# Inverse blocks kept in HBM by groups of four tiles, first loads moved, and a TensorE loop over tiles 1 to 14

**Profile.** One profiled execution on the slowest core, in us unless ns is written; L12 is line 12 of the kernel. 1 busy time (PEld: TensorE's weight loads), 2 busy tenths in 40 slices (PEclk: granted clock), 3 DMA queues, 4 the chain that ended last, 5 costly groups with the idle time before them and its releaser, 6 DMA issues. The chain is left out here.

```text
span 450.3 us, 19804 instructions
## 1 busy us (share of the span) xinstructions
PE 339.6 (75%) x8080; PEld 279.6 (62%) x8080; DVE 272.2 (60%) x656; ACT 182.2 (40%) x442; POOL 250.6 (56%) x369
## 2 busy tenths in 40 slices
PE   0879987534876899799762811699999999999940
PEld 0558765423765777677542611489897888978830
DVE  5779888912123566467656779355676656666540
ACT  3567664632233684787632700123122232222400
POOL 3021398735975799755604500718677777766451
PEclk9989998665556999899955555599999999999985
DMA  7015445654837478887601330334556655665430
GB/s 227 1 54 182 134 151 152 198 149 125 229 84 173 126 200 234 245 259 231 194 7 32 112 144 1 97 114 55 129 139 146 150 111 125 150 151 132 82 36 9
DMA packets 54191, 59.31 MB, mean 132 GB/s; under 512 B 22207, under 2 KB 48349, under 8 KB 53871
## 3 DMA queue, kind: packets, MB, share of 16 engines
q1 hardware_dynamic: 43249, 36.61, 26.9%
q0 software_dynamic: 10288, 20.06, 20.4%
q10 hardware_dynamic: 592, 1.77, 1.3%
HBM read 30.05 MB, written 16.45 MB: 103 GB/s over the span
## 5 line engine op out<-in xcount | busy, mean ns | idle before, releaser
L1723 POOL DMA_INDIRECT out<-yo,give x39 | 66.2, 1697 | 43.0 <-DMA out<-yo,give 24.0
L1707 POOL DMA_INDIRECT row<-d_x,take x39 | 39.2, 1006 | 35.8 <-POOLq L1268 24.2
L1583 PE MATMUL ps<-xs,w_up 128*128 128x256 f16 x384 | 56.8, 277 | 2.1 <-ACT hw L1653 1.6
L1642 ACT ACTIVATE xb<-xs 64x256 f16<-64x256 f16 (+1 forms) x23 | 8.8, 384 | 102.2 <-DVE xs L1664 102.2
L850 POOL TENSOR_SCALAR kx<-kvt,cst 128x192 f32<-128x192 f32 x32 | 32.7, 1033 | 28.0 <-PE ps L1137 16.0
L1583 PEld LDWEIGHTS ps<-xs,w_up 128*128 x384 | 37.3, 98 | 11.0 <-issue 3.9
L1692 DVE TENSOR_TENSOR hl<-hw,hh 128x512 f16<-128x512 f32 (+1 forms) x69 | 42.8, 620 | 2.4
L1700 DVE TENSOR_SCALAR yo<-ps,slot_gate 128x192 f32<-128x192 f32 x39 | 14.8, 414 | 38.9 <-PE ps L1607 38.9
L1653 ACT ACTIVATE hw<-ps 128x512 f32<-128x512 f32 (+1 forms) x69 | 31.4, 515 | 5.3 <-PE ps L1583 5.3
L1607 PE MATMUL ps<-pjh,hh 128*128 x192 | 31.7, 247 | 0.0
L1607 PE MATMUL ps<-pjh,hl 128*128 x192 | 31.5, 246 | 0.0
(11 more groups left out here) (251 smaller groups left out, 945.7 us busy)
## 6 DMA issues: line engine op xcount, KB each, us to landing
own_up<-w_up SPq DMA_DIRECT2D x28, 192.0 KB
pjs<-wproj POOLq DMA_DIRECT2D x7, 576.0 KB, 7.4
d_kv<-kvw SPq DMA_DIRECT2D x8, 384.0 KB, 4.0
d_pt<-w_up SPq DMA_DIRECT2D x16, 192.0 KB, 2.0
kvt<-d_kv SPq DMA_DIRECT2D x16, 192.0 KB, 4.3
pt<-d_pt SPq DMA_DIRECT2D x16, 192.0 KB, 3.9
x_sb<-wfc POOLq DMA_DIRECT2D x8, 384.0 KB, 5.2
fcs<-wfc POOLq DMA_DIRECT2D x6, 384.0 KB
```

The source lines that it names most:

```text
L1583: last = nc.tensor.matmul(ps[:, NP * u + m // 2, (m % 2) * n:(m % 2 + 1) * n], w[k][:, m * 128:(m + 1) * 128], x, start=(k == 0), stop=(k ...
L1707: nc.gpsimd.indirect_dma_start(row[s % RB][:, half, :], None, d_x.rearrange("p t c -> (p t) c"), bass.IndirectOffsetOnAxis(ap=take[:, at:a ...
L1723: nc.gpsimd.indirect_dma_start(out, bass.IndirectOffsetOnAxis(ap=give[:, at:at + 1], axis=0), yo[s % YB][:, half, :], None, compute_op=ALU ...
```

**Old kernel.**

| | before |
|---|---|
| median of 3 runs | 455.25 us (450.58 to 456.19) |
| profiled execution: time, span of the trace | 452.09 us, 450.3 us |
| busy share of TensorE, VectorE, ScalarE, GpSimd | 75%, 60%, 40%, 56% |
| last DMA issue of the first block, first matmul of the scan | 104.43 us, 106.28 us |
| first and last state product of the scan (line 1127) | 111.74 us, 222.39 us |
| last VectorE operation of the scan's block | 240.62 us |
| granted TensorE clock, 112 to 133 us | 0.50 |
| granted clock, 133 to 140, 140 to 147, 147 to 182 us | 0.74, 0.56, 1.00 |
| granted clock, 182 to 189, 189 to 224 us | 0.76, 1.00 |
| an undisturbed tile of the scan at clock 1.00 (152.94 to 158.77 us) | 5.83 us |

**Computes.**

```python
def step(S, inp):                       # one chunk of 16 tokens, per image and head
    kk = jnp.einsum('bhid,bhjd->bhij', ki, ki)
    T = eye + jnp.where(strict, bi[..., :, None] * kk, 0.0)
    rhs = bi[..., None] * (vi - jnp.einsum('bhcd,bhde->bhce', ki, S))
    U = jax.scipy.linalg.solve_triangular(T, rhs, lower=True)
    qk = jnp.einsum('bhid,bhjd->bhij', qi, ki)
    O = jnp.einsum('bhcd,bhde->bhce', qi, S) + jnp.einsum('bhij,bhje->bhie', jnp.where(incl, qk, 0.0), U)
    S_new = S + jnp.einsum('bhcd,bhce->bhde', ki, U)
    return (S_new, O)
...
x = x + _L0_conv_ref(_ln_c(x), ...)     # q, k, v, beta; the scan over 16 chunks; the projection Wo
t = t + _L0_ffn_ref(_ln_t(t), ...)      # 8 experts, gelu, 2 per token
```

**Patch.** The inverses of a group of four tiles are stored to HBM (a new tensor, four DMAs for each group), and each tile's inverse is loaded from there with one DMA, where there were four copies. The loads for tiles 0 and 1 of the scan are issued together at b = 7; at b = 5 stands the store of the first group. A tile's inverse is loaded three tiles ahead, not four. GpSimd issues the loads of experts 2 to 7 one tile earlier, and its eliminations are spread over the tiles anew. Three conversions of weights at the scan's end change places. TensorE's loop runs over tiles 1 to 14 in pairs, so that one tile is written out ahead of it and one behind it.

```diff
@@ -46,7 +46,7 @@
 QT, HS = 4, 4
 LP = 128 // HS
 INVERSE = {2: (0, 3), 3: (3, 8), 4: (8, 13), 5: (13, 20), 6: (20, 25), 7: (25, 30)}
-LATER = {0: (30, 34), 1: (34, 37), 2: (37, 40), 3: (40, 44), 4: (44, 49), 5: (49, 51), 6: (51, 55), 7: (55, 57), 8: (57, 60)}
+LATER = {0: (30, 34), 1: (34, 37), 2: (37, 40), 3: (40, 44), 4: (44, 47), 5: (47, 51), 6: (51, 53), 7: (53, 58), 8: (58, 60)}
 LH = H // HS
 ONE = 1
 WSCALE = 64.0
@@ -89,6 +89,7 @@
         d_n = dram("d_n", (NT, TP, C))
         d_pt = dram("d_pt", (NT, TP, 2 * C))
         d_q = dram("d_q", (NT, TP, C))
+        d_m = dram("d_m", (NT, TP, C))
 
         d_x = dram("d_x", (TP, NT, 2 * C), f16)
         d_b = dram("d_b", (2, E * (HID + C)), f16)
@@ -163,7 +164,7 @@
                              for n in ("ld_kv", "ld_q", "ld_p"))
         ld_m = [ctx.enter_context(nc.semaphore(f"ld_m{v}")) for v in range(RING)]
         end_n, end_p = (ctx.enter_context(nc.semaphore(n)) for n in ("end_n", "end_p"))
-        ln_ld, inverted = ([ctx.enter_context(nc.semaphore(f"{n}{q}")) for q in range(QT)] for n in ("ln_ld", "inverted"))
+        ln_ld, inverted, st_m = ([ctx.enter_context(nc.semaphore(f"{n}{q}")) for q in range(QT)] for n in ("ln_ld", "inverted", "st_m"))
 
         lanes_in = [half[:, first:last, :].rearrange("p e n -> p (e n)")[:, 0:4 * LH * CH * CH].bitcast(f32)
                     .rearrange("p (q i h j) -> p q i h j", q=2, i=CH, h=LH)
@@ -178,13 +179,18 @@
                               d_n[4 * q:4 * q + 4, :, :].rearrange("t (c i) w -> (t c) i w", i=CH)
                               [:, :, g * LH * CH:(g + 1) * LH * CH]).then_inc(ln_ld[q], 16)
 
+        def store_inverse(eng, q):
+
+            eng.wait_ge(inverted[q], 2 * (CH - 1))
+            for g in range(HS):
+                eng.dma_start(d_m[4 * q:4 * q + 4, :, :].rearrange("t (c i) w -> (t c) i w", i=CH)
+                              [:, :, g * LH * CH:(g + 1) * LH * CH],
+                              lane_m[q][LP * g:LP * g + LP, :, :, :].rearrange("p i h j -> p i (h j)")).then_inc(st_m[q], 16)
+
         def load_inverse(eng, c):
 
-            at = c % (NT // QT) * B
-            for g in range(HS):
-                eng.dma_start(mtc[c % RING][:, g * LH:(g + 1) * LH, :].rearrange("p h j -> p (h j)"),
-                              lane_m[c // (NT // QT)][LP * g + at:LP * g + at + B, :, :, :]
-                              .rearrange("p i h j -> p i (h j)")).then_inc(ld_m[c % RING], 16)
+            eng.wait_ge(st_m[c // QT], 16 * HS)
+            eng.dma_start(mtc[c % RING][:, :, :].rearrange("p h j -> p (h j)"), d_m[c, :, :]).then_inc(ld_m[c % RING], 16)
 
         def load_kv(eng, c):
             eng.dma_start(kvt[c % DEEP][:, :, :].rearrange("p h d -> p (h d)"), d_kv[c, :, :]).then_inc(ld_kv[c % DEEP], 16)
@@ -343,16 +349,13 @@
                         if b + 1 < B:
                             store_kvq(b + 1)
                         if b == 5:
+                            store_inverse(sp, 0)
+                        if b == 7:
                             for c in range(DEEP):
+                                load_inverse(sp, c)
                                 load_kv(sp, c)
                                 load_q(sp, c)
                                 load_p(sp, c)
-                        if b == 6:
-                            sp.wait_ge(inverted[0], 2 * (CH - 1))
-                            load_inverse(sp, 0)
-                            load_inverse(sp, 1)
-                        if b == 7:
-                            load_inverse(sp, 2)
                         store_scores(b, 1)
                     sp.wait_ge(s_wo, 16)
                     for u in range(3):
@@ -822,6 +825,8 @@
                         sp.wait_ge(qx_done, c - DEEP + 1)
                         load_q(sp, c)
 
+                    store_inverse(sp, 1)
+                    inverse_in(2)
                     kv_q_in(2)
                     inverse_in(3)
                     for c in range(NC - 2):
@@ -834,10 +839,10 @@
                             sp.wait_ge(end_p, 32)
                         sp.wait_ge(o_done, c + 1)
                         load_p(sp, c + 2)
-                        if c + 4 < NC:
-                            if c + 4 in (2 * QT, 3 * QT):
-                                sp.wait_ge(inverted[(c + 4) // QT], 2 * (CH - 1))
-                            inverse_in(c + 4)
+                        if c and c + 3 < NC:
+                            inverse_in(c + 3)
+                        if c in (4, 8):
+                            store_inverse(sp, c // QT + 1)
                         if c == 1:
                             sp.wait_ge(end_n, 32)
                             load_lanes(sp, QT - 1)
@@ -860,8 +865,8 @@
                         spread(kx[u], kvt[v][:, :, 0:D], kx_done)
                         if c == 0:
                             expert_in(pool, 0)
-                        elif c % 2 == 1 and c >= 5:
-                            expert_in(pool, (c - 1) // 2)
+                        elif c % 2 == 0 and c >= 4:
+                            expert_in(pool, c // 2)
                         for at in range(*LATER.get(c, (0, 0))):
                             eliminate(nc.gpsimd, pool, at)
 
@@ -891,14 +896,14 @@
                     def spread_m(c):
 
                         u, v = c % 2, c % RING
-                        dve.wait_ge(ld_m[v], 16 * HS * (c // RING + 1))
+                        dve.wait_ge(ld_m[v], 16 * (c // RING + 1))
                         if c >= 2:
                             dve.wait_ge(wy_done, c - 1)
                         nc.vector.tensor_tensor(
                             mb[u][:, :, :, :], mtc[v][:, :, :].unsqueeze(2).broadcast_to([128, H, 2, CH]),
                             bp[:, c, :, :].unsqueeze(3).broadcast_to([128, H, 2, CH]), ALU.mult).then_inc(mb_done, 1)
 
-                    def expert_low(i):
+                    def expert_low(i, lo=0, hi=2):
 
                         e, w = i // 2, i // 2 % 2
                         if i == 0:
@@ -910,10 +915,12 @@
                                                            ALU.mult, ALU.subtract).then_inc(fs_lo, 1)
                         else:
                             dve.wait_ge(fs_hi, 4 * e + 4)
-                            nc.vector.scalar_tensor_tensor(w_up[4][0:64, e, :], fcs[w][0:64, HID:2 * HID], WSCALE,
-                                                           w_up[1][0:64, e, :], ALU.mult, ALU.subtract).then_inc(fs_lo, 1)
-                            nc.vector.scalar_tensor_tensor(pjl[:, e, :], pjs[w][:, :], WSCALE, pjh[:, e, :],
-                                                           ALU.mult, ALU.subtract).then_inc(fs_lo, 1)
+                            if lo == 0:
+                                nc.vector.scalar_tensor_tensor(w_up[4][0:64, e, :], fcs[w][0:64, HID:2 * HID], WSCALE,
+                                                               w_up[1][0:64, e, :], ALU.mult, ALU.subtract).then_inc(fs_lo, 1)
+                            if hi == 2:
+                                nc.vector.scalar_tensor_tensor(pjl[:, e, :], pjs[w][:, :], WSCALE, pjh[:, e, :],
+                                                               ALU.mult, ALU.subtract).then_inc(fs_lo, 1)
 
                     def o_low(c):
                         dve.wait_ge(oh_done, c + 1)
@@ -927,9 +934,10 @@
                         dve.wait_ge(y_done, c + 1)
                         nc.vector.scalar_tensor_tensor(r_sb[:, c, :], ps[:, 7, 2 * TP:2 * TP + C], 1.0 / WSCALE, r_sb[:, c, :],
                                                        ALU.mult, ALU.add).then_inc(y_out, 1)
-                        dve.wait_ge(y_out, c + 1)
+                        dve.wait_ge(y_out, c + 1 + ONE)
                         nc.vector.bn_stats(st_sb[:, c, :], r_sb[:, c, :]).then_inc(bn_done, 1)
 
+                    dve.sem_inc(y_out, ONE)
                     spread_m(0)
                     nc.vector.memset(s_sb[0][:, :, :, :], 0.0).then_inc(s_ready, 1)
                     spread_m(1)
@@ -957,8 +965,8 @@
                             expert_low(c - 2)
                         if c:
                             y_in(c - 1)
+                    expert_low(NC - 2)
                     o_low(NC - 1)
-                    expert_low(NC - 2)
                     expert_low(NC - 1)
                     y_in(NC - 1)
                     dve.wait_ge(fs_lo, 3 * E)
@@ -1063,12 +1071,13 @@
                         o_in(c)
                         if c:
                             expert_high(c - 1)
+                        if c == NC - 1:
+                            expert_high(c)
                         if c < 2:
                             expert_in(act, 1, 2 * c, 2 + 3 * c)
                         if c + 1 < NC:
                             q_turned(c + 1)
                     o_high(NC - 1)
-                    expert_high(NC - 1)
 
                 @block.tensor
                 def _(pe):
@@ -1163,7 +1172,7 @@
```

(8 more changed lines are left out.)

**Effect.** Run time went up by 2.8%.

The changed kernel took 467.57 us (median of 4, 465.96 to 470.40), the kernel before 455.72 us in the same comparison (450.58 to 456.40). The ratio is 1.0278, 95% interval 1.0221 to 1.0335: slower by 2.8%.

What follows compares the result with a forecast made beforehand. SyncE's queue was taken to bound the first block's end, TensorE the scan. Savings of 3.8 us (first block), 3.8 (scan), 1.4 (loop) and 0.3 (reordered end) sum to 9.3 us, giving 446 us, range 439 to 453 us.

Steps and rivals of the forecast that it cites:

- the term for the scan: Scan: expert loads issued a tile earlier take off 2.3 us of TensorE's wait and about 1.5 us for the clock.
- The first block's gain: End of first block: 8.93 us of copies leave SyncE's queue, 5.5 us less net, counted as 3.8 us off.
- The loop: TensorE's scan loop: shorter code, tile 3's 0.91 us stall falling in a repeated execution; with the clock rising sooner, about 1.4 us.
- The way to the other side: Scan: late inverses or keys lose 1 us in each of 14 tiles, only first block's gain kept: 466 us; slower given 0.07.

**Why the prediction was wrong.**

The forecast was 446 us, faster by over 2% at 0.5 and slower by over 2% at 0.07; measured were 467.57 us, 2.8% slower than the kernel before.

**The main cause of the outcome is the earlier place of the expert loads in GpSimd's queue.** With the loads of experts 2 to 7 put back one tile, and nothing else, the changed kernel measured 0.9995 of the kernel before (0.9946 to 1.0045) instead of 1.0278; the early loads put alone into the kernel before cost 2.2% (ratio 1.0217, 1.0074 to 1.0361). GpSimd arrived one tile earlier at loads whose buffers ScalarE and VectorE were still converting, and stood 38.7 us there, 8.7 us before. The keys it spreads behind the loads came late, SyncE's queue waited 50.3 us for keys (11.9 us before), and the inverses in that queue reached VectorE late, 18.4 us of waiting where there had been none. VectorE does them ahead of the state that TensorE needs: where it waited 4.18 and 8.22 us for an inverse, TensorE stood 1.89 and 4.85 us for the state.

**What turned lateness into loss is the small slack of the inverses.** The change cut their lead from four tiles to three. In name that is 18 us; in the trace an inverse was issued at 149.54 us and used at 153.79 us in tiles that nothing disturbed, so the slack was 4.3 us, of which the landing takes 2.9 us in the middle and 7.3 us at worst. With every inverse four tiles ahead it was 10.3 us in such a tile (191.33 to 201.67 us in that kernel's trace). With the lead back at four and the expert loads left early the kernel measured 1.0055, so either one put back, the loads' place or the lead, removes most of the loss. Neither gives the forecast's gain. A kernel with late expert loads, and every inverse four tiles ahead, measured 0.9876; against that one the kernel with only the loads put back lacks 1.2 points, which is as far as the record prices the short lead (the two also differ in the places of stores and eliminations, and their intervals overlap a little).

The bytes of the weights take part. With one eighth of them, and all waits in place, the changed kernel measured 1.0106, so about 1.7 points go with the bytes, and the rest stays with the order of the queues and the short lead. These shares don't add up cleanly, because the collisions depend on which load meets which.

**The step that failed** is the term for the scan that took 2.3 us and about 1.5 us off "with the loads issued a tile earlier". It took an earlier place in the queue for an earlier issue. The issue has to wait for the buffer, whose end of conversion at VectorE was there to read in the trace before: for expert 3 it ended at 165.93 us (164.59 + 1.34) and GpSimd issued at 169.64 us, so 3.7 us could be had there. Expert 4 had the same 3.7 us and expert 2 had 0.6 us. For experts 5 to 7 GpSimd already stood at the buffer (8.7 us in all) and would only come to stand sooner, with keys and eliminations behind it. The sum set this standing, and the shorter lead of the inverses, at nothing; the scan came out 15.0 us longer between the two traces, where the forecast had it 3.8 us shorter by this term. ScalarE's wait of 3.96 us for weights, ahead of TensorE's 2.34 us, is gone after the change, but partly because the scan itself was late: ScalarE came to that conversion at 181.03 us, not at 176.42 us, and the last load had been issued at 170.74 us, not at 171.86 us. (The prediction called them expert 4 and tile 9, and the rows ahead of it say tile 9; by the order of the conversions and of the state products they were expert 3 and tile 8.)

**The first block's gain was right in kind; its size can't be told from one pair of traces.** Forecast 3.8 us from taking 8.93 us of copies out of SyncE's queue ahead of stores; the profiled run of the changed kernel shows 2.0 us, and VectorE's wait for the store fell from 6.29 to 2.13 us. Over all traces taken, the seven kernels with the moved loads begin the scan's state products at 108.3 us on average (105.0 to 113.1), the three without at 112.8 us (111.1 to 115.5): 4.5 us, from ranges that overlap.

**The loop was right.** Forecast 1.4 us; alone it gave 0.5% (ratio 0.9946, 0.9899 to 0.9994), some 2.5 us. In the trace of that kernel the 0.91 us stall of tile 3 is gone; the tile took 6.9 us there, 6.3 us in the changed kernel and 7.4 us before. What the stall was stays open.

**The way to the other side was named and priced too low in chance.** "A shorter lead, and GpSimd waits longer before its loads, so spread inverses or keys come late" gave 466 us, and it came so, in fewer and longer pieces: not 1 us in each of 14 tiles, but long tiles with TensorE at half clock behind them. That 466 lies so close to 467.57 is partly luck, since the pieces were sized otherwise. In the changed kernel tile 8 took 13.5 us (9.3 before) and tile 9 took 9.1 us (6.3 before), at a granted clock of 0.50 from 189 to 203 us, which is the 1.2 GHz level. Before, the clock over the same stretch was at 1.00, the 2.4 GHz level.

The collision part agrees with the Trainium skill: "DMA: Bandwidth & Descriptors", the section "Queues, rings and completion order", says that each DMA engine takes turns between the queues that have work for it, a packet at a time. By that rule a small load from SyncE's queue shares every engine with GpSimd's weights. The trace agrees in that the inverse's load took some 7 us to land with the DMA share at 1.03, against a median of 2.9 us; no run here shows the turns themselves.

What stays open: with the expert loads and the lead both put back, but the inverses of tiles 8 and 12 still three ahead, the kernel measured 1.0153 (1.0072 to 1.0234), more than with either alone. Its longest tile (15.7 us) had a store that took SyncE's queue 5.86 us, a wait of 2.1 us for that store to land, and the weights of an expert ahead of the late inverse. How much of the 1.5% each of them is isn't shown. Without seven eighths of the weights' bytes it measured 0.9837, but that also frees other waits. With every inverse four ahead it measured 0.9876 (0.9785 to 0.9967), so the route through HBM needn't cost. The kernel before itself ran from 451.7 to 461.4 us and from 454.2 to 461.2 us in the two comparisons that these numbers come from, so differences of 1% between them are weakly held. The three conversions that changed places at the scan's end weren't tried alone, and the new spread of eliminations neither.

**What to carry to other kernels.**

Moving a DMA issue forward in an in-order queue helps only if its buffer is free by then; otherwise the queue's owner stands, and everything behind it moves back (38.7 us of standing here for 3.7 us that could be had at two of six loads). Before moving one, read when the buffer's last reader ends, and list what stands behind the issue. A load that shares DMA engines with large transfers needs slack for its worst landing, not its median: here 7 to 9 us against 2.9 us. Read the slack from the trace, from issue to use, and not from the number of tiles in the code: a lead of three tiles of 6 us left 4.3 us, which did not hold; a fourth tile did.

**What the runs showed of the hardware that was not expected.**

- Landing times of one kind of load, 96 KB each, spread from 2.2 to 7.3 us within one execution of the changed kernel, and up to 9.1 us in another. Issuing varied too: four stores took SyncE's queue 2.6 and 2.9 us in one kernel and 5.86 us in another. The DMA share doesn't explain it by itself, since it was 1.03 during the store of 2.9 us and 1.04 during that of 5.86 us.
- Two edits that each won nearly all of the loss back (0.9995 and 1.0055) measured 1.0153 together, and 0.9876 once the last late loads had their slack. When collisions decide, single edits don't add.
- The start of the scan's products varied from 105.0 to 113.1 us among seven kernels whose code for the first block is the same, more than the 2.0 us that one pair of traces showed.
